# The first attention's first batch prepared inside the decaying attention

### What does this kernel compute?

```python
# decaying attention, per head: S = lam * S + k v ; o = q S
x = x + rms_norm(o) @ o_w.T                  # on layer_norm(x)
# first attention: queries from x, keys and values from the context
q = bf16(layer_norm(x)) @ Wq + bq
k = bf16(ctx) @ Wk + bk ;  v = bf16(ctx) @ Wv + bv
scores = where(causal & (mask > 0), q k / sqrt(16), -inf)   # 16 heads of 16
x = x + (softmax(scores) @ v) @ Wo + bo
```

### What was edited?

The tiles of the first attention's inputs are allocated in a class `BegunCausal` that outlives both phases. The decaying attention takes them as `begun`, loads the first context block and mask behind X, and does the preparation of batch 0 in pieces at the end of certain turns, in two PSUM banks of its own. The first attention's code ahead of its loop is gone, and its semaphores count from the second batch. The weights are cast in four pieces in turns 5 to 8 instead of in one behind the loop. The pack of the experts' weights and the second and third context blocks are now issued at the start of the phase without a wait.

```diff
+class BegunCausal:
...
+        self.ctx = sb("ctx", [P, 2, DC, S])
...
-def decay_attention(nc, ins, X, x, sh):
+def decay_attention(nc, ins, X, x, sh, begun):
...
+        p_xa = [ph.ps(f"p_xa{i}") for i in range(2)]
+        p_xad = p_xa[0][:, :].bitcast(BF16)[:, 0:512]
...
             sp.dma_start(sh.a[:, 0:LANE_A - 1], ins["pack_xa"]).then_inc(sh.sems["xa_in"], 16)
+            sp.dma_start(begun.ctx[:, 0, :, :], ins["ctx_turned"][0:1, :, :].rearrange("a (c p) s -> p (a c) s", p=P)).then_inc(xa_["ctx_in"], 16)
+            sp.dma_start(begun.raw[:, 0, :], ins["mask_BxS2_if1"][0:1, :].rearrange("a k -> (a k)").partition_broadcast(P)).then_inc(xa_["raw_in"], 16)
...
+            def mask_xa():
+                pool.wait_ge(xa_["raw_in"], 16)
+                pool.tensor_scalar(begun.key_off[:, 0, :], begun.raw[:, 0, :], 0.0, OFF, ALU.is_le, ALU.mult).then_inc(xa_["off_ready"], 1)
...
                 if has_next(b, 4):
                     norm_root(b + 4, s)
+                if b == 2:
+                    sides_xa()
+                if b == 4:
+                    context_xa()
+                if b == 5:
+                    mask_xa()
+                if b == 7:
+                    chain.done(pool.memset(begun.v[:, :, :, :, :], 1.0))
+                if b == 8:
+                    root_xa()
+                if b == 13:
+                    values_xa()
...
+            def columns_xa(n, bank, src, done):
+                for oc in range(DC):
+                    for ic in range(DC):
+                        last = pe.matmul(bank[:, oc * S:(oc + 1) * S], sh.w_xa[:, n, ic, oc * P:(oc + 1) * P], src[:, ic, :],
+                                         start=(ic == 0), stop=(ic == DC - 1))
+                last.then_inc(done, 1)
...
                 if has_next(b):
                     project(b + 1, 1 - s)
+                if b == 9:
+                    keys_xa()
+                if b == 10:
+                    turn_xa()
+                if b == 11:
+                    queries_xa()
+                    values_xa()
...
-            act.wait_ge(sh.sems["xa_in"], 16)
-            act.activation(sh.w_xa, sh.a[:, 0:4 * DC * D].rearrange("p (n c d) -> p n c d", n=4, c=DC), ACT.Copy).then_inc(sh.sems["xa_cast"], 1)
+                if 5 <= b < 9:
+                    weights_xa(b - 5)
+                if b == 10:
+                    read_xa("k_proj", begun.k_r, p_xa[1][:, :], "k_read")
+                    read_xa("turned_x", begun.xT, p_xad, "x_ready")
+                if b == 12:
+                    read_xa("q_proj", begun.q_r, p_xa[0][:, :], "q_read")
+                    read_xa("v_proj", begun.v_r, p_xa[1][:, :], "v_read")
...
                     measure(b + 4, s)
+                if b == 6:
+                    constants_xa()
+                if b == 8:
+                    measure_xa()
+                if b == 9:
+                    norm_xa()
+                if b == 11:
+                    finish_keys_xa()
+                if b == 13:
+                    finish_queries_xa()
                 chain.close()
+            for done in ("q_ready", "k_ready", "v_ready", "neg_ready"):
+                dve.wait_ge(xa_[done], 1)
...
-            load(0, 0, 0)
-            sp.wait_ge(s_["consts"], 1)
             sp.dma_start(sh.a[:, 0:E * D + E * (HC + DC)], ins["pack_moe"]).then_inc(sh.sems["moe_in"], 16)
...
-            prepare(0, 0, 0)
-            pool.wait_ge(s_["consts"], 1)
-            root(0)
-            chain.done(pool.memset(v[:, :, :, :, :], 1.0))
-            finish_values(0, 0)
-            chain.close()
...
-            project_keys(0)
-            turn_x(0)
-            project_queries(0)
-            project_values(0)
...
-            measure(0)
-            norm(0)
-            finish_keys(0, 0)
-            finish_queries(0, 0)
-            chain.close()
...
+        with ExitStack() as early:
+            begun_xa = BegunCausal(nc, early)
+            decay_attention(nc, ins, X, ins["x"], sh, begun_xa)
+            causal_attention(nc, ins, X, sh, begun_xa)
```

More of the change, by code:

```diff
@@ L197, in far_turns, with __init__, sb @@
         yield b, b // 2, b % 2
-def decay_attention(nc, ins, X, x, sh):
+PAIRS = H // 2
+UNITS = TB * PAIRS
+RB = 8
+OFF = 1e30
+VW = 2 * DH
+HG = P // VW
+class BegunCausal:
+    def __init__(self, nc, ctx):
+        def sb(name, shape, dt=F32):
+            return ctx.enter_context(nc.sbuf_tensor(f"xa_{name}", shape, dt))
+        self.ident_d = sb("ident_d", [P, P], BF16)
+        self.cols_r = sb("cols_r", [P, 2, DC], BF16)
+        self.cols_d = sb("cols_d", [P, 2, DC])
+        self.rows_d = sb("rows_d", [P, 2, D], BF16)
+        self.side = sb("side", [P, 2, 4])
+        self.stats = sb("stats", [P, TB, 6])
+        self.aggr = sb("aggr", [P, TB, 2])
+        self.rstd = sb("rstd", [P, TB])
+        self.ctx = sb("ctx", [P, 2, DC, S])
+        self.xn = sb("xn", [P, TB, D], BF16)
+        self.xT = sb("xT", [P, DC, S], BF16)
+        self.cT = sb("cT", [P, DC, S], BF16)
+        self.raw = sb("raw", [P, 2, S], I32)
+        self.key_off = sb("key_off", [P, 2, S])
+        self.neg = sb("neg", [P, 2, TB, S])
+        self.q_r = sb("q_r", [P, DC, S], BF16)
+        self.q_f = sb("q_f", [P, DC, S], BF16)
+        self.k_r = sb("k_r", [P, DC, S], BF16)
+        self.v_r = sb("v_r", [P, TB, D], BF16)
+        self.v_f = sb("v_f", [P, TB, D], BF16)
+        self.q = sb("q", [P, 2, 2, DC, S], BF16)
+        self.k = sb("k", [P, 2, DC, S], BF16)
+        self.v = sb("v", [P, 2, TB, H, VW])
+def decay_attention(nc, ins, X, x, sh, begun):
     with Phase(nc, "dec") as ph:
@@ L226, in decay_attention @@
         p_m = [ph.ps(f"p_m{i}") for i in range(2)]
+        p_xa = [ph.ps(f"p_xa{i}") for i in range(2)]
+        p_xad = p_xa[0][:, :].bitcast(BF16)[:, 0:512]
+        w_xa_raw, cols_xa, rows_xa = cut(sh.a, 4 * DC * D, 2 * DC, 2 * D)
         loaded = ph.sem("loaded")
@@ L240, in decay_attention @@
         chain_v, chain_a = ph.sem("chain_v"), ph.sem("chain_a")
+        names = ("cast ctx_in raw_in ident_set ones_set consts c_ready off_ready neg_ready measured var_eps rstd_ready normed "
+                 "k_proj k_read k_ready turned_x x_ready q_proj q_read q_ready v_proj v_read v_ready chain_p")
+        xa_ = {n: ph.sem(f"xa_{n}") for n in names.split()}
         block = ph.block()
@@ L270, in norm_root, with sides_xa @@
                 inverse_root(pool, rstd[:, s, :], aggr[:, s, :, 1], 1.0, LN_EPS, minus_half[:, :], var_eps, rstd_ready, n, stood_p)
+            chain = Chain(pool, xa_["chain_p"])
+            def sides_xa():
+                side = begun.side
+                pool.tensor_copy(begun.ident_d[:, :], ident[:, :]).then_inc(xa_["ident_set"], 1)
+                chain.done(pool.memset(side[:, :, :], -1.0 / DH ** 0.5))
+                chain.wait()
+                for n in range(2):
+                    chain.done(pool.affine_select(out=side[:, n, :], in_=side[:, n, :], compare_op=ALU.is_ge, fill=0.0,
+                                                  base=-DH * n, pattern=[[-2 * DH, 4]], channel_multiplier=1))
+                chain.wait()
+                for n in range(2):
+                    chain.done(pool.affine_select(out=side[:, n, :], in_=side[:, n, :], compare_op=ALU.is_ge, fill=0.0,
+                                                  base=DH * n + DH - 1, pattern=[[2 * DH, 4]], channel_multiplier=-1))
+                chain.wait()
+                pool.sem_inc(xa_["ones_set"], 1)
@@ new lines, in context_xa @@
+            def context_xa():
+                pool.wait_ge(xa_["ctx_in"], 16)
+                pool.tensor_copy(begun.cT[:, :, :], begun.ctx[:, 0, :, :]).then_inc(xa_["c_ready"], 1)
+            def mask_xa():
+                pool.wait_ge(xa_["raw_in"], 16)
+                pool.tensor_scalar(begun.key_off[:, 0, :], begun.raw[:, 0, :], 0.0, OFF, ALU.is_le, ALU.mult).then_inc(xa_["off_ready"], 1)
+                wait_alone(pool, stood_p, (xa_["off_ready"], 1))
+                for t in range(TB):
+                    last = pool.affine_select(out=begun.neg[:, 0, t, :], in_=begun.key_off[:, 0, :], compare_op=ALU.is_ge,
+                                              fill=OFF, base=t * P, pattern=[[-1, S]], channel_multiplier=1)
+                last.then_inc(xa_["neg_ready"], 1)
@@ new lines, in root_xa, with values_xa @@
+            def root_xa():
+                wait_alone(pool, stood_p, (xa_["measured"], 1))
+                inverse_root(pool, begun.rstd[:, :], begun.aggr[:, :, 1], 1.0, LN_EPS, minus_half[:, :], xa_["var_eps"], xa_["rstd_ready"], 0, stood_p)
+            def values_xa():
+                wait_alone(pool, stood_p, (xa_["v_read"], 1), (xa_["consts"], 1))
+                for t in range(TB):
+                    chain.done(pool.tensor_tensor(begun.v_f[:, t, :], begun.v_r[:, t, :], begun.rows_d[:, 0, :], ALU.add))
+                chain.wait()
```

(178 more changed lines are left out.)

6 lines of the change are left out of this document (removed).

### What does the profiler show before the change?

The page is one execution under the profiler, slowest core; times in us unless marked ns, Lnnn a source line. Parts: engine busy times, 40 slices in busy tenths (PEclk is TensorE's granted clock), DMA queues, the critical chain, the costliest instruction groups (busy, mean ns, idle before and its releaser), DMA issues. The chain is left out here.

```text
span 1913.2 us, 40742 instructions
## 1 busy us (share of the span) xinstructions
PE 1688.4 (88%) x13407; PEld 1386.2 (72%) x13412; DVE 1188.3 (62%) x4106; ACT 1117.4 (58%) x2568; POOL 685.6 (36%) x857
## 2 busy tenths in 40 slices
PE   6678777769999999999997899999996899999995
PEld 5555555557788888888996678777785677777774
DVE  6689999857401110110114899999983798888884
ACT  5499999942222222222334666666662788888884
POOL 4523232321211111100104466666652235455544
PEclk9899999979999999999999999999999899999997
DMA  3100000025855555545976100000001111111110
GB/s 122 48 27 25 20 25 20 2 73 171 291 171 186 196 167 191 193 160 193 327 234 198 39 23 23 23 13 22 23 12 42 35 35 35 35 35 35 35 63 28
DMA packets 111697, 171.96 MB, mean 90 GB/s; under 512 B 6833, under 2 KB 86577, under 8 KB 110865
## 3 DMA queue, kind: packets, MB, share of 16 engines
q1 hardware_dynamic: 95248, 142.55, 22.6%
q0 software_dynamic: 6480, 17.70, 3.1%
q10 hardware_dynamic: 9776, 9.31, 1.4%
HBM read 143.45 MB, written 26.08 MB: 89 GB/s over the span
## 5 line engine op out<-in xcount | busy, mean ns | idle before, releaser
L2040 ACT ACTIVATE moe_hT<-moe_p_h,lane_a 128x256 f32<-128x256 f32 (+1 forms) x344 | 131.3, 433 | 371.2 <-PE moe_p_h L1982 371.1
L1982 PE MATMUL moe_p_h<-moe_gT,moe_w 128*128 128x256 f32 (+1 forms) x1376 | 254.1, 343 | 0.8 <-issue 0.8
L1992 PE MATMUL moe_p_y<-moe_w,moe_hT 128*128 128x256 f32 x1136 | 252.6, 380 | 0.7 <-ACT moe_hT L2040 0.7
L1982 PEld LDWEIGHTS moe_p_h<-moe_gT,moe_w 128*128 128x128 f32 x1376 | 226.6, 191 | 24.5 <-issue 1.0
L1459 ACT ACTIVATE xb_pr<-xb_sc,xb_nmax 128x256 f32<-128x256 f32 x512 | 222.6, 502 | 19.5 <-DVE xb_nmax L1543 17.8
L1992 PEld LDWEIGHTS moe_p_y<-moe_w,moe_hT 128*128 128x128 f32 x1136 | 212.9, 191 | 27.7 <-ACT moe_hT L2040 1.1
L1872 POOL DMA_INDIRECT moe_gx<-moe_tokens,moe_source_i x71 | 67.4, 949 | 455.4 <-PE moe_p_t L1969 399.4
L860 ACT ACTIVATE xa_pr<-xa_sc,xa_nmax 128x256 f32<-128x256 f32 (+1 forms) x512 | 203.8, 452 | 17.1 <-DVE xa_nmax L940 16.7
L1543 DVE CUSTOM_DVE_ANT_0 xb_sc<-xb_p_s,xb_neg 128x256 f32<-128x256 f32 x512 | 187.0, 419 | 40.9 <-PE xb_p_s L1284 39.2
L2185 DVE TENSOR_TENSOR moe_gy<-moe_p_y,lane_a 128x256 f32<-128x256 f32 x71 | 27.5, 420 | 229.2 <-PE moe_p_y L1992 229.2
L2160 DVE COPY moe_gT<-moe_p_t 128x512 f32<-128x512 f32 (+1 forms) x43 | 25.7, 598 | 230.9 <-PE moe_p_t L1969 230.9
(11 more groups left out here) (347 smaller groups left out, 3503.5 us busy)
## 6 DMA issues: line engine op xcount, KB each, us to landing
moe_w<-in_L_ffn_w_dram SPq DMA_DIRECT2D x86, 1024.0 KB
moe_rows_out<-moe_gy ACTq DMA_DIRECT2D x28, 256.0 KB
xb_kv<-moe_w SPq DMA_DIRECT2D x18, 256.0 KB, 5.2
X<-in_x_dram SPq DMA_DIRECT2D x4, 1024.0 KB, 9.6
xa_ctx<-in_ctx_turned_dram SPq DMA_DIRECT2D x16, 256.0 KB, 3.0
moe_tokens<-moe_XN_s SPq DMA_DIRECT2D x16, 256.0 KB, 2.3
xb_k_in<-xb_kv SPq DMA_DIRECT2D x16, 256.0 KB, 2.7
xb_v_in<-xb_kv SPq DMA_DIRECT2D x16, 256.0 KB, 3.2
```

The source lines that it names most:

```text
L1982: last = pe.matmul(p_h[n % 3][:, k * width:(k + 1) * width], w1[:, r, ic, (2 * n + k) * P:(2 * n + k + 1) * P], gT[:, r % 2, ic, 0:width], ...
L1992: last = pe.matmul(p_y[:, t * D:(t + 1) * D], hT[:, hc, t * P:(t + 1) * P], w2[:, r, hc, :], start=(hc == 0), stop=(hc == HC - 1))
L2040: last = act.activation(hT[:, 2 * n + k, 0:width], p_h[n % 3][:, k * width:(k + 1) * width], ACT.Gelu, bias=b1[:, bass.ds(e * HC + 2 * n + ...
```

### How long did it take before?

| | |
|---|---|
| time, median of 3 runs | 1917.11 us (1916.32 to 1921.38) |
| profiled execution, its own time | 1914.93 us |
| its span, first to last instruction | 1913.2 us |
| mean granted TensorE clock | 0.970 |
| busy in 40 to 60 us: PE, DVE, ACT, POOL | 17.79, 16.44, 13.53, 12.02 of 20 us |
| busy in 80 to 100 us: PE, DVE, ACT, POOL | 9.51, 11.31, 9.18, 10.34 of 20 us |
| busy in 140 to 160 us: PE, DVE, ACT, POOL | 15.91, 18.46, 19.04, 6.41 of 20 us |

### Did it help?

The kernel needs nearly the same time, 0.35% less.

The kernel takes 1910.05 us (1907.68 to 1916.75, 22 runs) against 1916.97 us before (1913.64 to 1923.14, 22 runs): a ratio of 0.9965, interval 0.9956 to 0.9975, so 4.8 to 8.4 us of 1917 are gone. The profiled execution's span is 1906.1 us against 1913.2.

What follows compares the result with a forecast made beforehand. The prediction saw a seam between the two attentions with hardly an engine busy, bound by a chain of short steps. It summed 1917.1 - 10.2 + 3 = 1909.9 us, allowed for the clock, and predicted 1909.5 us, range 1904.5 to 1914.5.

Steps and rivals of the forecast that it cites:

- gain of 13.2 us for this seam: Between decaying and first attention: with the batch ready in advance, scores start near 77.5 instead of 90.67, about 13.2 us earlier.
- The gain behind the seam is cut by a wait: At the second batch's norm: VectorE waits longer for its preparation; norm at 87.3 instead of 97.53, leaving 10.2 us gain.
- the price of the pieces in the turns: In the decaying attention's turns: short pieces mostly fit, some overrun their gaps; 3 us lost in all.
- list of causes: In the turns: constants, statistics, mask, memset and ScalarE's wait each overrun their gap by some tenths to one microsecond.
- the constants and statistics: Pieces in the decaying attention, each said to overrun its gap by some tenths to one microsecond.
- the memset: Memset of the values during the decaying attention, said to overrun its gap by some tenths to one microsecond.
- ScalarE's wait for the turned input: In the decaying attention, said to overrun its gap by some tenths to one microsecond.
- The mask's share: The mask piece in the decaying attention, said to overrun its gap by some tenths to one microsecond.
- a microsecond open for TensorE's clock: Granted clock of 0.50 at 84 to 86 us may stay higher if TensorE rests less: another microsecond or so gained.
- The other side: Decaying attention's ring passes on every inserted piece in full, some 15 us against 10.2 gained: 1922 us; slower, chance 0.06.

Runs made afterwards that it cites:

- the changed kernel's second profile: The changed kernel run once more, unaltered, on one chip beside the kernel before: 1911.44 us, a ratio of 0.9975 to the kernel before.

### Why was the prediction right on the time, and where its terms were off?

The forecast was 1909.5 us, in 1904.5 to 1914.5, and the measured 1910.05 us, a ratio of 0.9965 (0.9956 to 0.9975) to the kernel before.

- **The main cause: a chain of short steps between two stages is hidden.** Before, 14.53 us passed from the last addition of the decaying attention to the first scores, and in them no engine was busy for half of the time (GpSimd 6.13 us, VectorE 5.42, TensorE 3.69, ScalarE 1.89); now 1.42 us pass. The forecast had a gain of 13.2 us for this seam, the traces show 13.11. That the hiding is the cause, and not the new tiles, banks and transfer order, was tested: with the same pieces, all but the weight casts, in one lump behind the turns the seam was 13.74 us and the kernel took 1920.71 us, 1.002 times the time before.
- **The gain behind the seam is cut by a wait, as forecast.** The second batch's context is issued only when the stage starts, behind a 1.09 MB pack, so GpSimd idled 9.11 us for it and VectorE 5.22 us before the second batch's norm (1.67 before the change). The way from the first scores to that norm grew by 3.46 us; the forecast had 3.0. With that context loaded during the decaying attention the norm followed without a wait, 5.28 us earlier, and the kernel took 1906.46 us, ratio 0.9941.
- **The step that failed is the price of the pieces in the turns.** The forecast took 3 us for them; the last addition came 4.59 us later, 4.39 of them between the first addition and the last. Its list of causes was also partly wrong. It named the constants and statistics, rightly: VectorE's set one addition each back by 1.1 and 0.9 us, also when GpSimd's mask and memset stood elsewhere, though part of that came back in later turns. It named the memset and ScalarE's wait for the turned input, and neither shows a cost of its own: the addition behind the memset's turn slipped by the same 0.92 us without the memset, and across the turn behind the turned input the lag (how much later an addition comes than before the change) went from 2.70 to 2.77 us. The mask's share is not known. Missing in the list, or not told from VectorE's constants, are two costs. GpSimd's constants in turn 2 took 0.9 us, and behind them TensorE's granted clock fell to 0.50 from 39 to 42 us, where it was 1.00 before the change. And the end of the loop, with the projections of queries and values on TensorE and VectorE's finishing of the queries, took 1.6 us from batch 12 to the last, over a third of the 4.39. With GpSimd's constants and memset put ahead of the first turn and its mask moved to turn 12 the stretch fell to 2.74 us, and the clock stayed at 1.00 in the turns.
- **That the median came so close is in part luck.** With the terms as measured the sum is 1917.0 - 13.1 + 4.6 + 3.5 = 1912.0 us, still inside the range, but 2.5 above the forecast. The forecast also left a microsecond open for TensorE's clock, if it stayed above 0.50 at 84 to 86 us. It was 0.50 there again. TensorE's granted clock was back at 1.00 from 97 us and stayed there to 350, before the change from 107 us. The Trainium skill, TensorE: Matmul & The Clock Gate, section What's actually happening, says that the array runs at 1.2 or 2.4 GHz by how busy it has recently been; the trace agrees with the two levels (0.50 and 1.00). But the earlier rise doesn't show a microsecond: between the second batch's norm and the attention's last addition to X the lead over the kernel before grew from 5.06 to 5.86 us in one profile of the changed kernel and only from 5.42 to 5.59 in the other, where the clock was back at 97 us too. The medians gave 6.9 us over 22 runs and 5.4 over another 11. Where the rest of the 6.9 lies is not shown.
- **The other side did not come.** The forecast gave a small chance to a slower kernel, for the case that the turns pass on every inserted piece in full, some 15 us; they grew by 4.39 us.

So 13.11 of seam, less 4.59 in the turns and 3.46 at the second batch, are 5.06 us at the second batch's norm, and 5.86 (5.59 in the other profile) at the end of the attention; the times over 22 runs say 4.8 to 8.4.

### What carries over to other kernels?

Work that only prepares a stage belongs into the slack of the stage before it, in pieces no longer than the wait that the ring's engines show in a turn (here 0.60 us on VectorE). VectorE's pieces of about one microsecond set the next addition back by 1.05 and 0.92 us here, of which a part came back in later turns; its norm of 0.70 us in a turn left the additions as late as they were (by 2.87, then 2.93 us). When a seam is closed, look at once at the next thing that the old seam had covered: here the second batch's load, worth another 5.28 us at its norm, for issuing two transfers earlier. Count the gain at a landmark right behind the change, then in times over many runs.

### What did the runs show that was not expected?

- VectorE's norm of two tiles, 0.74 us elsewhere, took 2.19 us at 81.86 us beside GpSimd's memset of 1.80 us, begun at 81.78 (in the kernel with all pieces but the weight casts in one lump behind the turns; before the change the same 2.19 and 1.80), and 0.70 us when it stood in turn 9. So a piece of the chain also got shorter by being moved. The Trainium skill, SBUF — State Buffer, section Who interferes with whom, says that certain VectorE operations and GpSimd share ports as an exclusive lock, so that the later one blocks; this case's rows agree with it.
- The experts' stage, whose code is the same in all these kernels, varies between executions by as much as this change moves. From the first attention's last addition to X to the first gather of tokens it took 495.2 - 406.6 = 88.6 us before, 86.8 and 85.1 in the two profiles of the changed kernel, and 90.7 with the second context loaded during the decaying attention. That is why this last kernel's profiled span, 1905.5 us, is that of the changed kernel's second profile, although its times are 5 us lower (1906.46 against 1911.44).
- In the profile of the kernel with the pieces in one lump, the second addition came 5.85 us after the first instead of 3.54, with a projection of eight matmuls taking 3.65 us where the same takes 1.97 us in the changed kernel's turns. This is some 2 us of one execution, long before the place to which the pieces were moved.
